# One attention layer on one core: loop over head pairs written out, a second order of events, weight split on GpSimd

## The chip, the core and the metric

The kernel runs on one core of a Trainium2 chip. The metric is device microseconds from the start to the end of one execution; lower is better. All numbers ahead of the result belong to the kernel before.

## What is computed

One sequence of 2048 positions with 128 features goes through a layer norm, 16-head causal attention with 64 features a head, a residual, a second layer norm, and a linear layer with ternary weights on activations rounded to 8 bits. All inputs and outputs are float32.

```python
q = (ln(x) @ Wq), k = (ln(x) @ Wk), v = (ln(x) @ Wv)      # 16 heads of 64
logits = q k^T / 8, causal;  attn = softmax(logits);  x = x + (attn v) @ Wo + bo
y = round(ln(x) / s) clipped to +-127, times s            # s = max(act_scale, 1e-5)
out = x + y @ (W_ternary - 1)^T + bias
```

## The kernel before, in words

**Units and items.** Heads are taken two at a time: eight pairs. The 2048 queries form four blocks of 512. A *unit* is one (block b, tile j of 128 keys), j up to the diagonal: 4 + 8 + 12 + 16 = 40 units a pair. For a unit TensorE makes the scores of both heads, keys in partitions (L600 with the rounded parts of q and k, L603 with what the rounding left and with the row maxima, which are subtracted in the same product), ScalarE takes the exponential (L725), GpSimd masks the diagonal tile (L1088), and TensorE multiplies by v (L621). The sum over keys is kept on the side: GpSimd adds `probs` tiles into `acc` (L1109, L1113), and in blocks 2 and 3 VectorE does so for the second head (L864, L868). The row maxima come first, from 80 *items* a pair: TensorE makes logits with queries in partitions (L584) into two PSUM tiles `max_ps`, and VectorE reduces them (L835, L840, and L843 on the diagonal). Items run 44 ahead of the units, so an item cannot be made before the one two back has been reduced.

**Events.** What is done once a block stands in the table `EVENTS`, by unit number: the projections "k" and "q" of the next pair (TensorE L504 to L506, three products each since both operands are split in a rounded and a rest part; then ScalarE writes the rounded parts, L693 and L694; then VectorE subtracts them to get the rest parts, L787 twice), "v" of the next two pairs in odd pairs, "shift" (the row maxima turned, L532), "sum" (the sums over keys, L536 and L537, inverted by VectorE in L810, L814 and L818, and multiplied onto the output of attention in L826) and "out" (the product with Wo, L557, which VectorE adds to `yT`, L798). All events share one PSUM tile, `misc`. So before TensorE starts an event it waits until the previous one in the table has been drained, whatever kind it was.

**The order in a step.** A step is one unit. TensorE in an odd step does two items, the scores, then the event; in an even step the scores, two items, the values of two units (L621 eight times, four matmuls in two passes), then the event. VectorE in step s first handles the event of step s-1, then its two items, then the sum into `acc` (function `unit`), then the division. A "sum" event is spread between the items.

**The weights.** `split_weights` (L878, L880) splits the next pair's weights on VectorE behind the items of unit 7: q and k (128x256) for an odd pair, q, k and v (128x512) for an even one. The event at unit 8, a "k", needs them.

**The loop.** `all_steps` runs pairs 0 to 5 as three turns of a loop of two pairs each (80 steps from unit 8 of pair 0); pairs 6 and 7 are written out. In the loop each wait's number comes from a register (line L160). Inside the loop body the last instruction of a turn on TensorE is the "shift" of unit 7. What runs before the loop is the list `BEFORE`.

**Carriers.** A one-element instruction stands in front of each diagonal mask on GpSimd (L1087) and in front of 64 diagonal items on VectorE (L842). Nobody reads what they write.

Of the kernel before, what the change touches and what calls it, by code (L numbers as in the profile page):

```python
# [53 lines left out]
P = 128  # L54
# [11 lines left out]
FIRST = 8  # L66
SHARED = {2, 3}
# [18 lines left out]
    2: ("sum", -1, 3), 4: ("out", -1, 3), 6: ("sum", 0, 0), 7: ("shift", 0, 2), 8: ("k", 1, 0), 9: ("k", 1, 1),  # L86
# [8 lines left out]
    19: ("qturn", 0, 0), 20: ("prod", 0, 0), 25: ("qturn", 0, 1), 27: ("prod", 0, 1), 37: ("qturn", 0, 2),  # L95
# [28 lines left out]
class Pair:  # L124


    def __init__(self, off, i=None):
        self.off, self.i = off, i

    def __add__(self, n):  # L130
        return Pair(self.off + n, self.i)

    @property
    def parity(self):
        return self.off % 2

    @property
    def exists(self):
        return self.off >= 0 and (self.i is not None or self.off < PAIRS)

    @property
    def is_last(self):
        return self.i is None and self.off == PAIRS - 1

    @property
    def index(self):
        return self.off if self.i is None else self.i * 2 + self.off

    def count(self, per_pair, c):

        least = per_pair * self.off + c
        if self.i is None:
            return least if least > 0 else None
        assert least > 0, (per_pair, self.off, c)
        return self.i * (2 * per_pair) + least
# [41 lines left out]
def build(nc, x, wq, wk, wv, wo, bo, tw, fbias, ascale, out):  # L197
    with ExitStack() as ctx:
# [6 lines left out]
        def sem(name):  # L205
# [34 lines left out]
        columns = sb("columns", [P, 8])  # L240

        eps, bo_sb, scale_sb, scale_used, per_scale, carrier, pool_carrier, warm = (
            columns[:, n:n + 1] for n in range(8))
# [99 lines left out]

        def lows(kind, pair, arg):
# [25 lines left out]
        def bank(kind, pair, arg):  # L370
            first = pair.i is None and pair.off == 0
            return o_ps if first and (kind, arg) in BESIDE else misc

        def item_bank(pair, k):

            if pair.i is None and pair.off == 0 and k in EARLY_ITEMS:
# [3 lines left out]
        def event_gone(pe, kind, pair, arg):  # L380

            if pair.i is None and pair.off == 0 and (kind, arg) in POOL_HELPS:
# [780 lines left out]
```

## Time and profile before

| | us |
|---|---|
| median of 3 runs (lowest, highest) | 977.53 (974.75, 978.46) |
| the profiled execution, its own time | 977.08 |
| its span, first to last instruction | 975.4 |
| mean granted TensorE clock, share of full | 0.973 |

| engine | busy us | share of the span |
|---|---|---|
| TensorE (PE) | 876.2 | 90% |
| its weight loads (PEld) | 504.2 | 52% |
| VectorE (DVE) | 793.6 | 81% |
| ScalarE (ACT) | 417.0 | 43% |
| GpSimd (POOL) | 521.5 | 53% |

The span lies 1.7 us inside the profiled execution's own time. A matmul's record overlaps the next one's: the distance between two starts says what one costs, the length does not. In the profile SP is the engine that issues DMAs.

### The profile page before, as it was taken

How to read it: one execution, taken by the hardware profiler on the slowest of the kernel's cores; microseconds unless marked ns; L12 is line 12 of the kernel's file. 1: busy time of each engine (PE TensorE's matmuls, PEld its weight loads, DVE VectorE, ACT ScalarE, POOL GpSimd, SP SyncE). 2: the span in 40 equal slices, each digit the busy share in tenths (PEclk: the TensorE clock that was granted, in tenths of full speed). 3: DMA queues.
4: the chain of work that ended last, by engine and by line, in shares of the span. 5: the costliest groups of instructions: out<-in, count | busy, mean ns of one | idle time of the engine just before them, and what ended most of it. 6: DMA issues, size and time to landing. Idle time of an engine off the chain costs nothing.

```text
span 975.4 us, 15744 instructions
## 1 busy us (share of the span) xinstructions
PE 876.2 (90%) x3929; PEld 504.2 (52%) x3929; DVE 793.6 (81%) x1849; ACT 417.0 (43%) x605; POOL 521.5 (53%) x588
## 2 busy tenths in 40 slices
PE   4787999999998999999998999999999999998883
PEld 2443554555564554555654455555655554554542
DVE  7557889879877698888877698888887898869885
ACT  2532543345543444445543444344543444433551
POOL 6534454664456454664447453774447554763570
PEclk9979999999999999999999999999999999998995
DMA  3100121111000111111101111010101111000000
GB/s 89 33 22 2 36 45 44 24 30 33 12 6 21 36 44 44 23 30 23 23 1 24 36 36 53 12 41 23 23 1 23 25 45 44 18 16 1 22 1 22
DMA packets 27928, 26.48 MB, mean 27 GB/s; under 512 B 11200, under 2 KB 19136, under 8 KB 27328
## 3 DMA queue, kind: packets, MB, share of 16 engines
q1 hardware_dynamic: 27840, 25.46, 10.5%
q8 instruction: 37, 0.61, 0.3%
q14 instruction: 51, 0.42, 0.1%
HBM read 3.28 MB, written 1.05 MB: 4 GB/s over the span
## 4 chain that ended last, share of the span: by engine, by line
PE 63%; DVE 14%; issue 9%; POOL 5%; ACT 3%; DVEq 0%; POOLq 0%; ACTq 0%
PE o_ps L621 20%; PE max L584 11%; PE st L600 9%; PE st L603 9%; PE misc L557 3%; DVE part_max L835 3%; POOL acc L1113 2%; PE misc L536 2%; PE misc L504 2%; POOL acc L1109 1%; ACT probs L725 1%; DVE o_norm L826 1%; DVE acc L868 1%; PE misc L517 1%; POOL probs L1088 1%
## 5 line engine op out<-in xcount | busy, mean ns | idle before, releaser
L1113 POOL TENSOR_TENSOR acc<-acc,probs 128x512 f32<-128x512 f32 (+5 forms) x256 | 344.5, 1346 | 242.9 <-ACT probs L725 223.0
L725 ACT ACTIVATE probs<-st 128x1024 f32<-128x1024 f32 (+1 forms) x320 | 280.5, 896 | 357.7 <-PE st L603 342.3
L835 DVE TENSOR_REDUCE part_max<-max 128x1 f32<-128x512 f32 x384 | 254.3, 682 | 50.3 <-PE max L584 47.3
L621 PE MATMUL o_ps<-probs,v 128*64 128x512 f32 (+3 forms) x1280 | 277.5, 549 | 8.2 <-POOL probs L1088 7.0
L868 DVE TENSOR_TENSOR acc<-acc,probs 128x512 f32<-128x512 f32 (+1 forms) x192 | 156.6, 816 | 2.6 <-ACT probs L725 0.7
L621 PEld LDWEIGHTS o_ps<-probs,v 128*64 128x64 f32 x1280 | 75.1, 137 | 139.8 <-issue 90.6
L1109 POOL TENSOR_TENSOR acc<-probs 128x512 f32<-128x512 f32 (+2 forms) x32 | 54.0, 1688 | 95.4 <-ACT probs L725 95.4
L840 DVE TENSOR_REDUCE part_max<-max 128x1 f32<-128x256 f32 (+1 forms) x188 | 76.6, 408 | 11.9 <-PE max L584 11.7
L1087 POOL TENSOR_TENSOR columns<-columns 128x1 f32<-128x1 f32 x128 | 42.4, 331 | 71.0 <-ACT probs L725 68.9
L843 DVE CUSTOM_DVE_ANT_0 junk<-max,mask_qk 128x128 f32<-128x128 f32 x252 | 71.0, 282 | 3.8 <-issue 3.0
L600 PE MATMUL st<-qx_0a,kx_0a 128*128 128x512 f32 (+2 forms) x160 | 63.5, 397 | 7.1 <-issue 5.7
L584 PE MATMUL max<-kx_1b,qx_1b 128*128 128x512 f32 (+2 forms) x160 | 54.4, 415 | 12.8 <-DVE part_max L835 12.7
L600 PE MATMUL st<-qx_1a,kx_1a 128*128 128x512 f32 (+2 forms) x160 | 63.6, 397 | 1.6 <-ACT probs L725 1.6
L584 PE MATMUL max<-kx_0a,qx_0a 128*128 128x512 f32 (+2 forms) x158 | 54.2, 416 | 10.3 <-DVE part_max L835 8.3
L584 PE MATMUL max<-kx_0b,qx_0b 128*128 128x512 f32 (+2 forms) x158 | 54.0, 414 | 8.8 <-DVE part_max L835 7.4
L600 PE MATMUL st<-qx_0b,kx_0b 128*128 128x512 f32 (+2 forms) x160 | 59.1, 370 | 0.0
L600 PE MATMUL st<-qx_1b,kx_1b 128*128 128x512 f32 (+2 forms) x160 | 58.6, 366 | 0.0
L1088 POOL TENSOR_SCALAR_AFFINE_SELECT probs<-probs 128x256 f32<-128x256 f32 x128 | 55.5, 434 | 0.0
L584 PE MATMUL max<-kx_1a,qx_1a 128*128 128x512 f32 (+2 forms) x160 | 53.0, 405 | 1.0 <-DVE part_max L835 0.7
L584 PEld LDWEIGHTS max<-kx_1b,qx_1b 128*128 128x128 f32 x160 | 28.5, 189 | 43.5 <-DVE part_max L835 25.1
L584 PEld LDWEIGHTS max<-kx_0b,qx_0b 128*128 128x128 f32 x158 | 28.2, 189 | 35.5 <-DVE part_max L835 22.0
L826 DVE TENSOR_TENSOR o_norm<-o_raw,recip 128x512 f32<-128x512 f32 x32 | 45.8, 1432 | 0.3
(161 smaller groups left out, 1401.1 us busy)
## 6 DMA issues: line engine op xcount, KB each, us to landing
v<-xn SPq DMA_DIRECT2D x4, 1024.0 KB, 4.6
kx_0a<-kx_0a SPq DMA_DIRECT2D x16, 128.0 KB, 2.2
kx_0b<-kx_0b SPq DMA_DIRECT2D x16, 128.0 KB, 2.3
kx_1a<-kx_1a SPq DMA_DIRECT2D x16, 128.0 KB, 2.3
kx_1b<-kx_1b SPq DMA_DIRECT2D x16, 128.0 KB, 2.3
x_sb<-in_L_attn_x SPq DMA_DIRECT2D x4, 256.0 KB, 3.5
qy_0a<-qx_0a SPq DMA_DIRECT2D x8, 128.0 KB, 2.2
qy_0b<-qx_0b SPq DMA_DIRECT2D x8, 128.0 KB, 2.3
```

Source lines behind the costliest of these rows:

```text
L584: pe.matmul(to[:, 0:w], qx[pair.parity][h][:, BLOCK * b + P * r:BLOCK * b + P * (r + 1)], kx[pair.parity][h][:, BLOCK * ch:BLOCK * ch + w] ...
L600: pe.matmul(to[:, c0:BLOCK], kx[pair.parity][h][:, keys], qx[pair.parity][h][:, BLOCK * b + c0:BLOCK * (b + 1)], start=True, stop=False, s ...
L603: mm = pe.matmul(to[:, c0:BLOCK], ky[pair.parity][h][:, keys], qy[b % 2][h][:, c0:BLOCK], start=False, stop=True, skip_group_check=True)
L621: mm = pe.matmul(o_ps[HEAD * h:HEAD * (h + 1), c0:BLOCK], v_sb[pair.parity][:, j, HEAD * h:HEAD * (h + 1)], probs[u % RING][:, h, c0:BLOCK ...
L725: act.activation(probs[u % RING][:, :, c0:BLOCK], st_ps[u % 2][:, :, c0:BLOCK], ACT.Exp, scale=SCALE).then_inc(probs_done, 1)
L835: dve.tensor_reduce(part_max[:, b, row, ch:ch + 1], logits[:, :], AX.X, ALU.max).then_inc(max_taken, 1)
L840: dve.tensor_reduce(part_max[:, b, row, b:b + 1], logits[:, 0:P * r], AX.X, ALU.max)
L843: dve.tensor_tensor_reduce(out=junk[row % 2][:, :], in0=logits[:, P * r:P * (r + 1)], in1=mask_qk[:, :], scale=1.0, scalar=LOWEST, op0=ALU ...
L868: dve.tensor_tensor(to[:, c0:BLOCK], to[:, c0:BLOCK], probs[u % RING][:, B, c0:BLOCK], ALU.add).then_inc(acc_shared, 1)
L1088: pool.affine_select(out=tile, in_=tile, compare_op=ALU.is_ge, fill=0.0, base=0, pattern=[[0, 2], [1, P]], channel_multiplier=-1).then_inc ...
L1109: pool.tensor_tensor(to[:, :, c0:BLOCK], probs[(u - 1) % RING][:, heads, c0:BLOCK], probs[u % RING][:, heads, c0:BLOCK], ALU.add).then_inc ...
L1113: pool.tensor_tensor(to[:, :, c0:BLOCK], to[:, :, c0:BLOCK], probs[u % RING][:, heads, c0:BLOCK], ALU.add).then_inc(acc_pool, 1)
```

## The change

Five things are done at once.

1. The loop is gone: all eight pairs are written out, with constants where registers stood.
2. Both carriers are gone.
3. `split_weights` leaves VectorE, but for pair 0. GpSimd does it: pair 1's behind unit 7 in `BEFORE`, and that of pair n+2 behind the sum of unit 35 of pair n.
4. On VectorE, in an odd step, a "k", "q" or "out" of the step before is handled behind the two items instead of ahead of them.
5. The table: k1 moves from unit 9 to 11, out1 from 17 to 18, the shift behind it from 18 to 19, k3 from 19 to 21, out2 from 29 to 30, the shift behind it from 30 to 31, and v5 from 31 to 29. In the last pair the first block's "qturn" and "prod" go from 19 and 20 to 21 and 22.

```diff
+SPLIT = 35
 EVENTS = {
...
-    17: ("out", 0, 1), 18: ("shift", 0, 3), 19: ("k", 1, 3), 20: ("v", 1, 1), 22: ("v", 1, 2),
+    18: ("out", 0, 1), 19: ("shift", 0, 3), 20: ("v", 1, 1), 21: ("k", 1, 3), 22: ("v", 1, 2),
...
-    29: ("out", 0, 2), 30: ("shift", 1, 1), 31: ("v", 1, 5), 32: ("v", 1, 6), 34: ("v", 1, 7),
+    29: ("v", 1, 5), 30: ("out", 0, 2), 31: ("shift", 1, 1), 32: ("v", 1, 6), 34: ("v", 1, 7),
...
-        def all_steps(eng, step):
-            with eng.Fori(0, PAIRS // 2 - 1) as i:
-                for off in range(2):
-                    for s in range(FIRST, FIRST + UNITS):
-                        step(Pair(off, i), s)
...
+        def all_steps(step):
+            for n in range(PAIRS):
+                for s in range(FIRST, FIRST + UNITS if n < PAIRS - 1 else max(LAST_EVENTS) + 2):
+                    step(Pair(n), s)
@@ vector, item
-                    else:
-                        dve.memset(carrier[:, :], 0.0)
@@ vector, unit
-                if u == FIRST - 1 and (now + 1).exists and now.exists:
-                    split_weights(now + 1)
@@ vector, step
+                    elif s % 2 and kind in ("k", "q", "out"):
+                        behind = [(kind, of, arg)]
...
                 for k in items[1:]:
                     item(*k)
+                for e in behind:
+                    event(*e)
@@ gpsimd, mask_diagonal
-                pool.tensor_tensor(pool_carrier, eps, eps, ALU.add)
@@ gpsimd
+                    if e[1] == FIRST - 1:
+                        split_weights(pool, Pair(1))
...
+                if u == SPLIT and (now + 2).exists:
+                    split_weights(pool, now + 2)
```

**VectorE, steps 9 to 11 of an even pair.** The first stretch is the program before, in pair 6: the subtractions of k0 have just begun (two L787), then the items of step 9, the subtractions of k1, the items of step 10, those of q0.

```order
L787 TENSOR_TENSOR ky_1a<-misc,kx_1a 64x512
L787 TENSOR_TENSOR ky_1b<-misc,kx_1b 64x512
L835 TENSOR_REDUCE part_max<-max 128x1
L840 TENSOR_REDUCE part_max<-max 128x1
L843 ISA junk,part_max<-max,mask_qk 128x128
L843 ISA part_max 128x1
L787 TENSOR_TENSOR ky_1a<-misc,kx_1a 64x512
L787 TENSOR_TENSOR ky_1b<-misc,kx_1b 64x512
L835 TENSOR_REDUCE part_max<-max 128x1 x2
L787 TENSOR_TENSOR qx_1a<-misc,qx_1a 64x512
L787 TENSOR_TENSOR qx_1b<-misc,qx_1b 64x512
```

The changed program at the same place in pair 0 (L841 there is L843 here).

```order
L787 TENSOR_TENSOR ky_1a<-misc,kx_1a 64x512
L787 TENSOR_TENSOR ky_1b<-misc,kx_1b 64x512
L835 TENSOR_REDUCE part_max<-max 128x1 x3
L841 ISA junk,part_max<-max,mask_qk 128x128
L841 ISA part_max 128x1
L787 TENSOR_TENSOR qx_1a<-misc,qx_1a 64x512
L787 TENSOR_TENSOR qx_1b<-misc,qx_1b 64x512
L787 TENSOR_TENSOR ky_1a<-misc,kx_1a 64x512
L787 TENSOR_TENSOR ky_1b<-misc,kx_1b 64x512
```

The subtractions of k0 stand behind the items of step 9, those of q0 behind the items of step 11, and k1's follow q0's at once, ahead of the items of step 12.

**TensorE, around the third "out" of pair 6.** Before, from the "out" to the "shift" behind it:

```order
L557 MATMUL misc<-o_norm,wo 128x512
L600 MATMUL st<-qx_0a,kx_0a 128x512
L603 MATMUL st<-qy_1a,ky_0a 128x512
L600 MATMUL st<-qx_0b,kx_0b 128x512
L603 MATMUL st<-qy_1b,ky_0b 128x512
L584 MATMUL max<-kx_1a,qx_1a 128x512 x2
L621 MATMUL o_ps<-probs,v 64x512 x4
L532 MATMUL misc<-ident,row_max 8x128
```

In the changed program (L558 and L533 are L557 and L532 here):

```order
L558 MATMUL misc<-o_norm,wo 128x512
L584 MATMUL max<-kx_1a,qx_1a 128x256
L584 MATMUL max<-kx_1a,qx_1a 128x512
L600 MATMUL st<-qx_0a,kx_0a 128x512
L603 MATMUL st<-qy_1a,ky_0a 128x512
L600 MATMUL st<-qx_0b,kx_0b 128x512
L603 MATMUL st<-qy_1b,ky_0b 128x512
L533 MATMUL misc<-ident,row_max 8x128
```

Eight values matmuls stood between the two events; now two items and four scores do.

**GpSimd, units 35 and 36 of pair 0 in the changed program** (L1100 and L1075 are L1113 and L1088 here; the first row holds units 26 to 35):

```order
L1100 TENSOR_TENSOR acc<-acc,probs 128x512 x10
L348 CAST w_split<-w_raw 128x512
L350 TENSOR_TENSOR w_split<-w_raw,w_split 128x512
L1075 AFFINE_SELECT probs<-probs 128x2x128
L1100 TENSOR_TENSOR acc<-acc,probs 128x512
L1075 AFFINE_SELECT probs<-probs 128x2x128
```

The cast and the subtraction of the weights stand between the sum of unit 35 and the mask of unit 36.

## Rows read from the trace of the kernel before

**Rows 1.** The page, busy time by engine.

```profile
PE 876.2 (90%) x3929; PEld 504.2 (52%) x3929; DVE 793.6 (81%) x1849; ACT 417.0 (43%) x605; POOL 521.5 (53%) x588
```

**Rows 2.** L536, windows around the first "sum" of pairs 2 to 7: lengths (ns), first to last start.

```profile
L536 PE MATMUL misc<-acc,ones x2: 592/592/592, 307.6 to 308.1; 128*64 128x512 f32 x2
...
L536 PE MATMUL misc<-acc,ones x2: 592/592/592, 420.2 to 420.6; 128*64 128x512 f32 x2
...
L536 PE MATMUL misc<-acc,ones x2: 592/592/592, 530.9 to 531.4; 128*64 128x512 f32 x2
...
L536 PE MATMUL misc<-acc,ones x2: 592/592/592, 642.4 to 642.8; 128*64 128x512 f32 x2
...
L536 PE MATMUL misc<-acc,ones x2: 592/592/592, 753.1 to 753.5; 128*64 128x512 f32 x2
...
L536 PE MATMUL misc<-acc,ones x2: 592/592/592, 859.3 to 859.7; 128*64 128x512 f32 x2
```

**Rows 3.** Timeline, TensorE at the loop's second turn: start us, us, what, idle before.

```profile
313.07 0.79 PE L600 MATMUL st<-qx_0a,kx_0a 128*128 128x512 f32 x1 [2.79 <-issue]
...
315.93 3.56 PE L621 MATMUL o_ps<-probs,v 128*64 128x512 f32 x8
```

**Rows 4.** Timeline, the same values matmuls in pair 6, written out.

```profile
757.07 1.94 PE L621 MATMUL o_ps<-probs,v 128*64 128x512 f32 x8
```

**Rows 5.** Timeline, steps 7 to 9 of pair 6.

```profile
756.95 0.42 DVE L880 TENSOR_TENSOR w_split<-w_raw,w_split 128x256 fp32r<-128x256 f32 x1
...
756.96 2.63 POOL L1113 TENSOR_TENSOR acc<-acc,probs 128x1024 f32<-128x1024 f32 x1 [0.79 <-ACT probs L725]
...
757.29 2.86 DVE L826 TENSOR_TENSOR o_norm<-o_raw,recip 128x512 f32<-128x512 f32 x1
...
760.80 1.09 PE L584 MATMUL max<-kx_0a,qx_0a 128*128 128x512 f32 x2 [0.88 <-DVE part_max L835]
```

**Rows 6.** Timeline, the same place in an odd pair.

```profile
203.59 0.68 DVE L826 TENSOR_TENSOR o_norm<-o_raw,recip 128x512 f32<-128x512 f32 x1
...
203.72 0.50 PE L504 MATMUL misc<-xT_hi,w_split 128*128 128x512 f32 x1 [0.88 <-DVE w_split L880]
```

**Rows 7.** Timeline, end of the part before the loop.

```profile
88.09 1.83 DVE L878 CAST w_split<-w_raw 128x256 fp32r<-128x256 f32 x1
...
91.13 0.66 PE L584 MATMUL max<-kx_0a,qx_0a 128*128 128x384 f32 x1 [2.30 <-DVE part_max L835]
```

**Rows 8.** Timeline, steps 10 to 12 of pair 6.

```profile
766.84 0.40 PE L506 MATMUL misc<-xT_hi,w_split 128*128 128x512 f32 x1
...
767.78 0.28 PE L603 MATMUL st<-qy_1b,ky_0b 128*128 128x256 f32 x1
...
768.59 0.69 DVE L787 TENSOR_TENSOR qx_1b<-misc,qx_1b 64x512 fp32r<-64x512 f32 x1
...
769.31 0.69 DVE L835 TENSOR_REDUCE part_max<-max 128x1 f32<-128x512 f32 x1
...
770.06 0.83 PE L584 MATMUL max<-kx_0b,qx_0b 128*128 128x512 f32 x2 [1.07 <-DVE part_max L835]
```

**Rows 9.** Timeline, steps 28 and 29 of pair 5.

```profile
708.58 0.68 DVE L868 TENSOR_TENSOR acc<-acc,probs 128x512 f32<-128x512 f32 x1
...
709.75 0.39 PE L603 MATMUL st<-qy_1b,ky_1b 128*128 128x512 f32 x1
...
710.00 0.69 DVE L787 TENSOR_TENSOR qx_0b<-misc,qx_0b 64x512 fp32r<-64x512 f32 x1
...
710.75 1.12 PE L557 MATMUL misc<-o_norm,wo 128*128 128x512 f32 x2 [0.61 <-DVE qx_0b L787]
```

**Rows 10.** Groups by line and form on GpSimd: busy, mean ns, idle before.

```profile
L1113 POOL TENSOR_TENSOR acc<-acc,probs 128x512 f32<-128x512 f32 x160 | 223.6, 1398 | 216.5 <-ACT probs L725 208.9 <-POOL probs L1088 3.9 <-POOL acc L1113 0.4
...
L1087 POOL TENSOR_TENSOR columns<-columns 128x1 f32<-128x1 f32 x128 | 42.4, 331 | 71.0 <-ACT probs L725 68.9 <-issue 1.5
```

**Rows 11.** Timeline, TensorE's values at the end of pair 6.

```profile
853.44 0.44 PE L621 MATMUL o_ps<-probs,v 128*64 128x128 f32 x4 [0.42 <-POOL probs L1088]
```

More of the change, by code:

```diff
@@ L124, with __init__, is_first @@
 class Pair:
-    def __init__(self, off, i=None):
-        self.off, self.i = off, i
+    def __init__(self, index):
+        self.index = index
     def __add__(self, n):
-        return Pair(self.off + n, self.i)
+        return Pair(self.index + n)
     @property
     def parity(self):
-        return self.off % 2
+        return self.index % 2
     @property
     def exists(self):
-        return self.off >= 0 and (self.i is not None or self.off < PAIRS)
+        return 0 <= self.index < PAIRS
+    @property
+    def is_first(self):
+        return self.index == 0
     @property
     def is_last(self):
[L143 to L147, printed above, removed]
+        return self.index == PAIRS - 1
     def count(self, per_pair, c):
[L151 to L155, printed above, removed]
+        value = per_pair * self.index + c
+        return value if value > 0 else None
 def wait(eng, sem, value):
@@ L239, in build @@
         fix = sb("fix", [P, TILES])
-        columns = sb("columns", [P, 8])
-        eps, bo_sb, scale_sb, scale_used, per_scale, carrier, pool_carrier, warm = (
-            columns[:, n:n + 1] for n in range(8))
+        columns = sb("columns", [P, 6])
+        eps, bo_sb, scale_sb, scale_used, per_scale, warm = (columns[:, n:n + 1] for n in range(6))
         fbias_sb = sb("fbias_sb", [P, DIM])
@@ L342, in normalise, with split_weights @@
             return ins
+        def split_weights(eng, pair):
+            wait(eng, wraw_in, pair.count(40, 40 if pair.parity else 48))
+            wait(eng, filled["q"], pair.count(BLOCKS, 0))
+            if not pair.parity:
+                wait(eng, filled["v"], pair.count(TILES // 4, 0))
+            n = slice(0, 2) if pair.parity else slice(0, 4)
+            eng.tensor_copy(w_split[:, HI, n, :], w_raw[:, n, :]).then_inc(w_hi, 1)
+            wait(eng, w_hi, pair.count(1, 1))
+            eng.tensor_tensor(w_split[:, LO, n, :], w_raw[:, n, :], w_split[:, HI, n, :].bitcast(F32),
+                              ALU.subtract).then_inc(w_done, 1)
         def lows(kind, pair, arg):
@@ L370, in bank @@
         def bank(kind, pair, arg):
-            first = pair.i is None and pair.off == 0
-            return o_ps if first and (kind, arg) in BESIDE else misc
+            return o_ps if pair.is_first and (kind, arg) in BESIDE else misc
         def item_bank(pair, k):
-            if pair.i is None and pair.off == 0 and k in EARLY_ITEMS:
+            if pair.is_first and k in EARLY_ITEMS:
                 return (max_ps[0], max_ps[1], st_ps[0][:, 0, :], st_ps[0][:, 1, :])[k % 4], 4
@@ L380, in event_gone @@
         def event_gone(pe, kind, pair, arg):
-            if pair.i is None and pair.off == 0 and (kind, arg) in POOL_HELPS:
+            if pair.is_first and (kind, arg) in POOL_HELPS:
                 pe.wait_ge(spare_full, POOL_HELPS.index((kind, arg)) + 1)
@@ L486, in step @@
                     move_v(now)
-                if u == 0 and now.exists and not (now.i is None and now.off == 0):
+                if u == 0 and now.exists and not now.is_first:
                     fill_qy(now, 1)
             out_dram = out.rearrange("o (t p) d -> p (o t) d", p=P)
-            all_steps(sp, step)
+            all_steps(step)
             sp.wait_ge(out_done, 16 * BLOCKS)
@@ L571, in wo_loads @@
             def wo_loads(pair):
-                n = pair.off // 2 + 1
-                return 16 * n if pair.i is None else pair.i * 16 + 16 * n
+                return 16 * (pair.index // 2 + 1)
             def item(pair, k):
@@ L774, in step @@
                     event(kind, of, arg)
-            all_steps(act, step)
+            all_steps(step)
         @block.vector
@@ L792, in event @@
                         add_attention(arg)
-                    elif pair.i is None and pair.off == PAIRS - 2:
+                    elif pair.index == PAIRS - 2:
                         dve.scalar_tensor_tensor(out=yT[:, at], in0=misc[:, :], scalar=bo_sb, in1=yT[:, at],
```

36 lines of the change are left out of this document (10 added, 26 removed), and 2 rows, old and new, of the table EVENTS.

## Prediction

> **What bounds the kernel now.** I read the page first, then the starts of each pair's first "sum", then the timeline of TensorE and VectorE step by step. TensorE is busy 90% of the span and VectorE 81% [rows 1]. They are coupled closely: an item of TensorE waits until VectorE has reduced the one two back, and every event waits until its predecessor has left the one tile `misc`. So neither runs alone, and the time is TensorE's work plus the places where it stands still for VectorE. The first "sum" of a pair gives the length of each pair [rows 2]: 112.6 us for pair 2, 110.7 for pair 3, 111.5 for pair 4, 110.7 for pair 5, 106.2 for pair 6. An odd pair also makes eight "v", so it is the longer one by right. Pairs 2 and 4 have the same work as pair 6. They differ in one thing: pair 6 is written out, while pairs 2 and 4 begin with the loop's jump back.
>
> **The jump back.** The first matmul behind it comes after an idle time of 2.79 us, which no semaphore explains [rows 3]. After that TensorE runs slower: eight values matmuls take 3.56 us, against 1.94 at the same place in pair 6 [rows 3, 4]. At half the granted clock (1.2 in place of 2.4 GHz) that is what it would be. Both together are the difference between the pairs: 112.6 - 106.2 = 6.4 and 111.5 - 106.2 = 5.3. Written out, both turns should go: **-11.7 us**. The entry into the loop is taken below. Bounds are 9 (if fetching straight code costs something) and 12. Cover: none, TensorE is idle there.
>
> **Entry.** In the part before the loop VectorE's cast of pair 1's weights takes 1.83 us and TensorE then waits 2.30 us for an item [rows 7]. The cast goes to GpSimd, behind the sum of unit 7, and is wanted only at step 8. I take **-3**, bounds -2.3 and -4 (if the slower clock behind the wait goes too).
>
> **Carriers.** GpSimd's 128 take 42.4 us of its time [rows 10], but it has that to spare; it counts only where values wait for a mask, 0.42 us at the end of pair 6 [rows 11], of which a carrier of 0.33 us can be most. VectorE's 64 are shorter. **-1**, bounds 0 and -3.
>
> **Weights off VectorE.** In step 7 the subtraction of weights (0.42 us) stands ahead of the division L826. GpSimd's sum starts at 756.96, L826 at 757.29, and L826 takes 2.86 us, ending just behind GpSimd's sum (756.96 + 2.63 = 759.59) [rows 5]. The same L826 takes 0.68 when it has no such neighbour [rows 6]. So L826 is held while GpSimd reads. Without the cast and the subtraction ahead of it, L826 would start at about 756.7, ahead of GpSimd's sum by 0.3 us, and be done at 757.4: VectorE is free 2.8 us earlier in each pair. TensorE now waits 0.88 us for an item there [rows 5], and in odd pairs 0.88 us for the weights themselves [rows 6]. What of the 2.8 us reaches TensorE is between 0.9 and 2.8 a pair; I take 1.5, near the row that shows a wait, since the rest only makes VectorE idle. Seven pairs: **-10.5**, bounds -6.3 and -20. Late next is the drain of `misc`.
>
> The Trainium skill (SBUF — State Buffer, Who interferes with whom) says that VectorE with two SBUF inputs and GpSimd reading SBUF exclude each other for a whole instruction, and that whoever issues first wins. By that rule, if GpSimd's sum still came first, this term would shrink to the 0.7 us of moved work, 4 us in all; the trace agrees with the rule (2.86 against 0.68 us). The same rule speaks against the change at unit 35, where the split now holds VectorE's L868 up.
>
> **The split on GpSimd.** A 128x512 operation takes 1.40 us there [rows 10], so cast and subtraction take at most 2.8 us for four parts (behind pairs 0, 2, 4) and 1.4 for two (behind 1, 3, 5). Queued behind them is the mask of unit 36, for which the values of step 38 wait, some 5 us later; they already wait 0.42 us at such a place in the next block [rows 11]. Bounds: 0, and 3 x 2.8 + 3 x 1.4 = 12.6 us. I take 1 us in the three large ones: **+3**. The wait for `w_done` at step 8 has 12 steps in hand and costs nothing.
>
> **Order and table.** What goes: VectorE no longer waits for ScalarE's rounded parts ahead of an item, which costs TensorE 1.07 us at step 12 [rows 8]; out2 no longer follows q3 at once, 0.61 us [rows 9]; out1 no longer follows k2 at once, where I take 0.5. That is 2.2 us a pair, 15 in all. What comes is a wait for `misc` in odd steps, since now the drain stands behind two items:
> - k1 in step 11, behind q0 of step 10. TensorE has scores done at 767.78 + 0.12 = 767.9. VectorE can take the items from 767.4, 2 x 0.69 us, then q0's subtractions, 2 x 0.69: 770.2 [rows 8]. Wait 2.3; one of the items is a short one, so 2.2.
> - v5 in step 29 of odd pairs, behind q3 of step 28. TensorE is ready at 709.75 + 0.23 = 710.0. L868 ends at 709.26, items and subtractions take 2.8 more: 712.1 [rows 9]. Wait 2.1.
> - q1 in step 13 behind out0, and the shifts in steps 19 and 31 behind out1 and out2. From the end of the event TensorE needs 1.5 us for items and scores (708.26 + 0.23 to 710.0 [rows 9]); VectorE needs 0.3 + 3 x 0.69 = 2.4. Wait 0.9, three times.
>
> So 2.2 + 2.7 = 4.9 us a pair, seven times, and 2.1 in three odd pairs: 40.6 us. Less the 15 that go, the upper end is **+25**. The lower end is -15: no new wait at all, if VectorE is ahead everywhere. I take **+16**, nearer the upper end because each piece stands on rows of its own place, but a third off: a wait of TensorE lets VectorE catch up, and of the later waits for items some then vanish. Behind a waiting event on TensorE stand the scores of the next step, and so ScalarE and GpSimd too. SP's queue sees the doubling of k1 two steps later and that of k3 two steps later, both well ahead of their readers (the next pair's items begin at step 18 with block 0 alone): nothing. The last pair has no k, q or v to be late, its "qturn" moves by two steps within idle time: nothing, bound 1 us either way.
>
> **The sum.** -11.7 - 3 - 1 - 10.5 + 3 + 16 = -7.2 us. The profiled execution took 977.1 (span 975.4 and 1.7 around it), the median is 977.5, so 977.5 - 7.2 = 970.3: I forecast **970 us**.
>
> **Rivals.**
> 1. *The new waits are mostly hidden.* Then order and table cost between -5 and +8 and the time is about 950 to 961. For it: VectorE has 2.8 us more a pair in the very stretch. Against: the waits I replayed are chains of VectorE's own work behind one event, not backlog. Chance 0.13.
> 2. *Break-even.* The new waits cost their full 25 us, or GpSimd's sum keeps coming first in step 7 and L826 stays held (+6): 970.3 + 9 = 979, or 976. For it: the margin at L826 is only 0.3 us. Chance 0.25, range 973 to 982.
> 3. *Slower: the clock.* A still TensorE loses its clock. The jump back shows it: the gap was about 3 us and the pair lost 6.4 [rows 2, 3], so the slower clock cost another 3. If the waits of k1 (seven times 2.2 us) and v5 (three times 2.1) are long enough, each costs 1 to 3 us on top: 10 to 30 us, so 980 to 1000. [...] Against: the waits of 0.88 and 1.07 us in pair 6 have no such sequel [rows 5, 8]. Chance 0.17, mostly 982 to 990.
> 4. *Written out is not free.* Straight code must be fetched as well, and the program is larger. If each pair cost a stall as a turn does now, the 11.7 us would not come: 982. Against: pairs 6 and 7 are written out and pair 6 is the shortest. Chance 0.08, with whatever else makes it slower.
>
> **How the numbers follow.** A measurement here tells from no change what is over 0.5%, 4.9 us. The forecast (963 to 972.6) has chance 0.37; with rival 1 that makes faster 0.50. Rival 2 is "same", 0.25. Rivals 3 and 4 are "slower", 0.25. The range leaves out the lower half of rival 1 and the upper part of rivals 3 and 4: 951 to 987. The forecast's own range is 962 to 977.
>
> **What would show it.** Pairs 2 and 4 close to pair 6 in length and no idle time of TensorE near 2.8 us: the loop. L826 at 0.7 us in step 7: the relief. TensorE waiting for `misc` at k1 (behind qx, about 2.2 us) and at v5, and at L533 behind `yT`: the table. The mask of units 36 and 37 late behind the cast on GpSimd: the split. Granted clock 1.00 in the middle pairs, or rival 3 is true. The forecast is wrong if the even pairs stay above 109 us, or if the waits behind L787 on TensorE add up to less than 10 us or more than 35.

## The result and the profile after

The changed kernel takes **992.12 us** (988.50 to 997.22, 4 runs) against 978.00 before on the same chip: ratio **1.0155**, 95% interval 1.0104 to 1.0205. It is slower by 1 to 2%; I had forecast 970, in a range of 951 to 987.

The page of the profiled execution (997.22 us, the longest of the four; span 995.5): busy time by engine, then 40 slices of the span.

```profile
PE 887.4 (89%) x3929; PEld 513.7 (52%) x3929; DVE 769.1 (77%) x1771; ACT 416.4 (42%) x605; POOL 507.0 (51%) x474
...
PE   4778899989899899989899899989999899997883
...
PEclk8879999999999999999999999999999999999886
```

TensorE has as many instructions as before and is busy 11 us longer [rows 1]; VectorE is busy 24.5 us less, and the end comes later all the same. The first "sum" of pairs 1 to 7, by windows on its line (L537 is L536 of before; last pair of numbers: first to last start), as [rows 2] have it:

```profile
L537 PE MATMUL misc<-acc,ones x2: 592/592/592, 199.4 to 199.8; 128*64 128x512 f32 x2
...
L537 PE MATMUL misc<-acc,ones x2: 592/592/592, 315.4 to 315.8; 128*64 128x512 f32 x2
...
L537 PE MATMUL misc<-acc,ones x2: 592/592/592, 424.7 to 425.1; 128*64 128x512 f32 x2
...
L537 PE MATMUL misc<-acc,ones x2: 592/592/592, 540.7 to 541.1; 128*64 128x512 f32 x2
...
L537 PE MATMUL misc<-acc,ones x2: 592/592/592, 650.0 to 650.4; 128*64 128x512 f32 x2
...
L537 PE MATMUL misc<-acc,ones x2: 592/592/592, 766.0 to 766.4; 128*64 128x512 f32 x2
...
L537 PE MATMUL misc<-acc,ones x2: 592/592/592, 874.3 to 874.7; 128*64 128x512 f32 x2
```

Odd pairs take 116.0 us (110.7 before), even ones 109.3 (112.6 and 111.5, with the jump back in them), pair 6 takes 108.3 (106.2). From the last of these starts to the end of the span it is 121.2 us, before 116.1. Pair 6 was written out in both, so something besides the loop got worse. The last pair makes no k, q or v for a next pair, so it isn't only these either.

The waits of TensorE over the whole program: destination, line, who was waited for; us in total, times, longest.

```profile
PE max L584 <- DVE part_max L835: 19.6, 24, 3.7
PE misc L563 <- DVE v L937: 12.9, 2, 8.3
...
PE misc L533 <- DVE yT L798: 10.0, 12, 1.1
PE misc L505 <- DVE qx_1b L787: 7.8, 4, 2.0
PE misc L518 <- DVE qx_0b L787: 6.3, 3, 2.1
PE misc L505 <- DVE qx_0b L787: 5.9, 3, 2.0
...
PE misc L505 <- DVE yT L798: 5.1, 6, 0.9
```

L505 behind qx is k1 (13.7 us), L518 is v5 (6.3), L533 behind yT are the two shifts (10.0), L505 behind yT is q1 (5.1): 35.1 us of new waits, where my replay gave 40.6. What follows such a wait of 2 us is in the timeline of TensorE at k1 in pair 3 (start us, us, what, idle before):

```profile
439.03 0.50 PE L505 MATMUL misc<-xT_hi,w_split 128*128 128x512 f32 x1 [1.95 <-DVE qx_0b L787]
439.37 0.39 PE L506 MATMUL misc<-xT_lo,w_split 128*128 128x512 f32 x1
...
441.38 1.05 PE L584 MATMUL max<-kx_1b,qx_1b 128*128 128x512 f32 x2
442.37 1.37 PE L621 MATMUL o_ps<-probs,v 128*64 128x256 f32 x8
```

and in windows of 1 us there (busy us of PE, PEld, DVE, ACT, POOL, then the granted clock):

```profile
438.00:439.00 1.00, 0.00 (x0) 0.00 (x0) 0.97 (x2) 0.00 (x0) 0.92 (x3) 1.00 0.00 0
439.00:440.00 1.00, 0.97 (x4) 0.84 (x5) 0.00 (x0) 0.00 (x0) 0.24 (x1) 1.00 0.00 0
440.00:441.00 1.00, 1.00 (x4) 0.73 (x4) 0.36 (x1) 0.94 (x2) 0.00 (x0) 0.50 0.00 0
441.00:442.00 1.00, 1.00 (x4) 0.62 (x2) 0.99 (x2) 0.60 (x2) 0.00 (x0) 0.50 0.00 0
442.00:443.00 1.00, 1.00 (x6) 0.45 (x6) 0.97 (x3) 0.64 (x1) 0.00 (x0) 0.50 0.55 127
443.00:444.00 1.00, 1.00 (x9) 0.60 (x6) 0.35 (x1) 0.21 (x1) 0.00 (x0) 0.79 0.60 135
```

TensorE stands still, resumes at 439.0, and from 440 to beyond 443 it is granted 0.50, which is 1.2 GHz; two item matmuls take 1.05 us where others take 0.6. Between the first "sum" of pair 1 and that of pair 7 there are nine such stretches of some 3.4 us, behind k1 in each pair and behind v5 in each odd one.

What I expected of the relief of VectorE is there too. At step 7 of pair 3 the division starts 0.03 us ahead of GpSimd's sum and takes 0.69 us, against 2.86 in [rows 5], where it started 0.33 us behind it; VectorE is done early and then has nothing to do:

```profile
428.34 0.69 DVE L826 TENSOR_TENSOR o_norm<-o_raw,recip 128x512 f32<-128x512 f32 x1
...
431.76 0.69 DVE L835 TENSOR_REDUCE part_max<-max 128x1 f32<-128x512 f32 x1 [1.53 <-PE max L584]
```

### The profile page after: what moved, and what is told of

The parts are those of the page before. It is cut to its first block, busy times and chain, and to the rows that moved or that the text cites. A ratio compares the mean times of both kernels' runs of the same rounds, so it can differ in the third digit from the quotient of the medians.

```text
span 995.5 us, 13023 instructions
## 1 busy us (share of the span) xinstructions
PE 887.4 (89%) x3929; PEld 513.7 (52%) x3929; DVE 769.1 (77%) x1771; ACT 416.4 (42%) x605; POOL 507.0 (51%) x474
## 3 DMA queue, kind: packets, MB, share of 16 engines
HBM read 3.28 MB, written 1.05 MB: 4 GB/s over the span
## 4 chain that ended last, share of the span: by engine, by line
PE 49%; DVE 25%; issue 14%; POOL 8%; ACT 4%; DMA 0%; POOLq 0%; DVEq 0%; ACTq 0%
PE o_ps L621 14%; PE max L584 10%; PE st L603 7%; PE st L600 7%; POOL acc L1100 6%; DVE part_max L835 5%; DVE acc L866 3%; DVE junk L841 2%; PE misc L558 2%; DVE part_max L840 2%; ACT probs L725 2%; PE misc L505 2%; DVE acc L862 1%; PE misc L537 1%; DVE yT L798 1%
## 5 line engine op out<-in xcount | busy, mean ns | idle before, releaser
L1100 POOL TENSOR_TENSOR acc<-acc,probs 128x512 f32<-128x512 f32 (+5 forms) x256 | 349.5, 1365 | 255.5 <-ACT probs L725 240.0
L621 PE MATMUL o_ps<-probs,v 128*64 128x512 f32 (+3 forms) x1280 | 283.5, 562 | 5.5 <-POOL probs L1075 4.9
L866 DVE TENSOR_TENSOR acc<-acc,probs 128x512 f32<-128x512 f32 (+1 forms) x192 | 152.3, 793 | 5.6 <-POOL probs L1075 3.8
L621 PEld LDWEIGHTS o_ps<-probs,v 128*64 128x64 f32 x1280 | 79.3, 142 | 143.9 <-issue 97.0
L1096 POOL TENSOR_TENSOR acc<-probs 128x512 f32<-128x512 f32 (+2 forms) x32 | 54.5, 1703 | 121.0 <-ACT probs L725 121.0
L1075 POOL TENSOR_SCALAR_AFFINE_SELECT probs<-probs 128x256 f32<-128x256 f32 x128 | 60.2, 470 | 69.1 <-ACT probs L725 66.8
L841 DVE CUSTOM_DVE_ANT_0 junk<-max,mask_qk 128x128 f32<-128x128 f32 x252 | 70.5, 280 | 16.4 <-PE max L584 15.1
L584 PE MATMUL max<-kx_0b,qx_0b 128*128 128x512 f32 (+2 forms) x158 | 56.3, 427 | 6.0 <-DVE part_max L835 4.5
L600 PE MATMUL st<-qx_0a,kx_0a 128*128 128x512 f32 (+2 forms) x160 | 60.5, 378 | 0.0
L505 PE MATMUL misc<-xT_hi,w_split 128*128 128x512 f32 x61 | 29.6, 485 | 23.0 <-DVE qx_1b L787 7.8
L810 DVE STREAM_TRANSPOSE recip<-misc 128x512 f32<-128x512 f32 x32 | 22.8, 713 | 29.1 <-PE misc L538 29.1
```

The costliest lines, as they stand in the source:

```text
L584: pe.matmul(to[:, 0:w], qx[pair.parity][h][:, BLOCK * b + P * r:BLOCK * b + P * (r + 1)], kx[pair.parity][h][:, BLOCK * ch:BLOCK * ch + w] ...
L600: pe.matmul(to[:, c0:BLOCK], kx[pair.parity][h][:, keys], qx[pair.parity][h][:, BLOCK * b + c0:BLOCK * (b + 1)], start=True, stop=False, s ...
L621: mm = pe.matmul(o_ps[HEAD * h:HEAD * (h + 1), c0:BLOCK], v_sb[pair.parity][:, j, HEAD * h:HEAD * (h + 1)], probs[u % RING][:, h, c0:BLOCK ...
L841: dve.tensor_tensor_reduce(out=junk[row % 2][:, :], in0=logits[:, P * r:P * (r + 1)], in1=mask_qk[:, :], scale=1.0, scalar=LOWEST, op0=ALU ...
L866: dve.tensor_tensor(to[:, c0:BLOCK], to[:, c0:BLOCK], probs[u % RING][:, B, c0:BLOCK], ALU.add).then_inc(acc_shared, 1)
L1075: pool.affine_select(out=tile, in_=tile, compare_op=ALU.is_ge, fill=0.0, base=0, pattern=[[0, 2], [1, P]], channel_multiplier=-1).then_inc ...
```

## The experiments

Fourteen kernels, in four sets; those of a set share a chip and its runs of the kernel before. Times of one and the same kernel scatter by some 10 us (the kernel before: 973.7 to 983.5; table_old: 986.4 to 998.8), and in the profiles a good part of that lies ahead of the first "sum", whose start goes from 76.9 to 83.6 us with no order in it. So beside the median each row has the time from the first "sum" to the end of the span (in the trace: span less the start of the first "sum"). It comes from one profiled execution a kernel, so its own scatter was not measured. In pairs 1 to 6 it is small: pairs of the same work agree within 0.2 us in most kernels. In the last pair it is not: the kernel before and loop_only have the same work there and take 116.1 and 117.6 us. And it can be larger: the fastest run of last_pair_old (977.0 us) leaves at most 898.4 us if it started no earlier than 76.9, the earliest start seen; its trace has 905.7. Differences of 1 or 2 us in that column are therefore no findings by themselves; the large ones agree with the medians (order and table: 38.3 us by the column, ratios 1.0155 and 0.9764).

| kernel | table | order | split | median us | ratio (95%) | from first sum | pair 0 | pairs 1-6 | last pair |
|---|---|---|---|---|---|---|---|---|---|
| before | old | old | VectorE | 975.9 to 978.3 | 1 | 896.2 | 117.7 | 662.4 | 116.1 |
| changed | new | new | GpSimd | 992.1 | 1.0155 (1.0104-1.0205) | 914.5 | 118.3 | 675.0 | 121.2 |
| loop_only | old | old | VectorE | 964.4 | 0.9867 (0.9834-0.9899) | 884.3 | 116.4 | 650.3 | 117.6 |
| no_carriers | old | old | VectorE | 963.6 | 0.9857 (0.9815-0.9898) | 878.7 | 115.7 | 647.4 | 115.5 |
| both_old | old | old | GpSimd | 955.5 | 0.9764 (0.9727-0.9801) | 876.2 | 114.9 | 644.8 | 116.5 |
| order_old | new | old | GpSimd | 981.2 | 1.0032 (1.0002-1.0061) | 901.8 | 115.7 | 665.1 | 121.0 |
| table_old | old | new | GpSimd | 991.8 | 1.0146 (1.0103-1.0188) | 907.7 | 118.2 | 674.0 | 115.6 |
| fill | new | new | GpSimd | 980.4 | 1.0023 (0.9999-1.0047) | 900.6 | 116.6 | 662.8 | 121.2 |
| outs_behind | new | outs only | GpSimd | 997.1 | 1.0193 (1.0158-1.0227) | 914.6 | 119.7 | 674.1 | 120.8 |
| kq_behind | new | k, q only | GpSimd | 970.2 | 0.9925 (0.9899-0.9951) | 891.5 | 113.9 | 653.7 | 123.9 |
| last_pair_old | new, last pair old | new | GpSimd | 982.4 | 1.0042 (1.0009-1.0074) | 905.7 | 116.6 | 674.6 | 114.6 |
| free_rule | new | rule | GpSimd | 948.2 | 0.9703 (0.9664-0.9742) | 866.6 | 111.8 | 636.4 | 118.4 |
| old_rule | old | rule | GpSimd | 942.5 | 0.9644 (0.9607-0.9681) | 864.1 | 111.8 | 636.5 | 115.7 |
| split_two | old | old | in two | 951.4 | 0.9726 (0.9694-0.9757) | 872.6 | 114.0 | 642.4 | 116.2 |
| rule_last_old | new, last pair old | rule | GpSimd | 943.7 | 0.9672 (0.9642-0.9702) | 863.7 | 111.7 | 636.5 | 115.5 |
| old_rule_split_two | old | rule | in two | **940.6** | 0.9644 (0.9611-0.9677) | 859.4 | 111.1 | 634.0 | 114.3 |

### Which of the five parts costs

**loop_only.** The kernel before with the loop written out; carriers, table, order and split as before.

```diff
-            with eng.Fori(0, PAIRS // 2 - 1) as i:
+            for n in range(PAIRS):
```

> The kernel before with its loop written out and nothing else moved. My theory (the loss is new waits of TensorE for the bank misc, the written-out loop is a real gain): two jumps back and what they queue are gone, 11.7 us, so 966 us (964 to 969), with the even pairs near 106 us and the odd ones near 110.7. If written-out code were itself slower (my rival 4, code not fetched in time), the odd pairs would be longer too and the time 972 to 985.

964.4 us; pairs 1 to 4 take 110.7, 106.1, 110.7, 106.0, so pairs 2 and 4 are 6.5 and 5.5 us shorter. 11.9 us less from the first sum. The loop's term was right, and rival 4 falls: the pairs written out are none of them longer.

**both_old.** The changed kernel with two parts put back.

```diff
-                    elif s % 2 and kind in ("k", "q", "out"):
-                        behind = [(kind, of, arg)]
@@ and EVENTS, LAST_EVENTS as before
```

> The changed kernel with the table of events and the order on VectorE put back: what is left is the loop written out, the carriers gone and the weights split on GpSimd. If the loss lies in order and table: 955 to 966 us, and no wait of about 2 us at k1 or v5. If GpSimd's split is what costs (its masks late for value products and for VectorE's sums): at least 8 us more than the kernel with only the loop written out, so 975 or above.

955.5. Loop, carriers and split together save 20.0 us from the first sum (896.2 - 876.2). The whole loss, and more, lies in order and table: 914.5 - 876.2 = **38.3 us** from the first sum, 30.2 of them in pairs 1 to 6, where both_old's window reads (length, PE busy, PEld, DVE, ACT, POOL busy, granted clock):

```profile
198.50:843.30 644.80, 617.46 (x2858) 360.34 (x2856) 538.86 (x1212) 296.54 (x432) 356.68 (x329) 1.00 0.11 28
```

TensorE is idle for 644.8 - 617.5 = 27.3 us of it; in the changed kernel it is 42.4.

**order_old** and **table_old.** One of the two put back.

```diff
@@ order_old
-                    elif s % 2 and kind in ("k", "q", "out"):
-                        behind = [(kind, of, arg)]
@@ table_old
-    8: ("k", 1, 0), 10: ("q", 1, 0), 11: ("k", 1, 1),
+    8: ("k", 1, 0), 9: ("k", 1, 1), 10: ("q", 1, 0),
...
```

> The changed kernel with only VectorE's order put back (subtractions and drains ahead of the items again), the new table kept. The 2-us waits come, by my theory, from the order: a subtraction put behind two items, with the next event one step later. Then this kernel is 958 to 972 us and the waits for qx_0b at k1 and v5 are under 1.3 us. If the table alone makes the loss, it stays at 985 or above.

> The changed kernel with only the old table put back, the new order kept. In the old table k1 stands one step behind k0 and q1 one behind an out-projection, so by my theory waits of about 2 us stand at k1 (and at out 29 behind q3) here too: 980 to 998 us. If order and table cost only together (the new table was meant to go with the order): above 998. If the order is harmless: 955 to 970.

The table alone costs 901.8 - 876.2 = 25.6 us, the order alone 31.5, both together 38.3. table_old came out as expected: 18 waits of 1.8 to 2.1 us in pairs 1 to 6. For order_old my expectation failed: the waits behind qx did shrink to 1.3 us, and it is still 981.2. Its timeline at step 9 of pair 3 shows why:

```profile
425.27 0.68 DVE L787 TENSOR_TENSOR ky_0a<-misc,kx_0a 64x512 fp32r<-64x512 f32 x1 [1.91 <-ACT kx_0a L693]
...
427.44 0.49 PE L584 MATMUL max<-kx_1b,qx_1b 128*128 128x512 f32 x1 [1.17 <-DVE part_max L835]
...
428.21 0.49 PE L584 MATMUL max<-kx_1b,qx_1b 128*128 128x512 f32 x1 [0.28 <-DVE part_max L841]
...
428.64 3.21 PE L621 MATMUL o_ps<-probs,v 128*64 128x512 f32 x8
```

VectorE sits 1.91 us idle for ScalarE's rounded k0, with two items of step 9 behind it in its queue; TensorE then waits 1.17 and 0.28 us for those items, and behind that the values matmuls take 3.21 us in place of 1.94: the clock again, behind waits hardly longer than the 0.88 and 1.07 us that I had called harmless. In the old table TensorE had an event, k1, in this step. The stretch from the first to the second "sum", in which this place lies, is 2.5 us longer than in both_old (26.5 against 24.0) in the five pairs in which the clock falls there, and 1.0 in the sixth: 13.5 of the 20.3 us by which order_old is longer in pairs 1 to 6.

**no_carriers.** loop_only without the two one-element instructions.

> The kernel with the loop written out (964.4 us) and also without the two carriers, nothing else. My term for them was 1 us (0 to 3): 961 to 965 us; then the split on GpSimd is worth some 8 us, since both together came out at 955.5. If the carriers were worth more (they stand on VectorE ahead of an item that TensorE waits for), 956 to 960, and the split is worth little, as the idle time of VectorE in the trace after would have it.

The median, 963.6, says little (957.6 to 966.5). From the first sum the carriers are worth 5.6 us (884.3 - 878.7). 3.5 of these stand in the stretch from a pair's fourth "sum" to the next pair's first, 0.5 us shorter in each (10.2, then 9.7). 2.1 stand in the last pair, where loop_only takes 1.5 us more than the kernel before for the same instructions, so some 4 us are safer than 5.6. The split is worth 2.5 (878.7 - 876.2), far under the 8 that the medians suggested. By segments between sums the split gains 1.2 us in odd and 0.8 in even pairs around step 7, and gives back 0.4 and 1.1 behind unit 35.

### Waits or the clock behind them

**fill.** The changed kernel with idle matmuls in the two long waits, written into the half of the score tile that the next unit overwrites; the output is untouched.

```diff
+FILL = {("k", 1), ("v", 5)}
+FILLERS = 8
...
+                    if (kind, arg) in FILL and now.exists:
+                        wait(pe, probs_done, now.count(UNITS, u))
+                        for _ in range(FILLERS):
+                            pe.matmul(st_ps[(u + 1) % 2][:, 0, :], xT[HI][:, 0:P], xT[HI][:, 0:BLOCK],
+                                      start=True, stop=True, skip_group_check=True)
                     event(kind, of, arg, prev_event(pair, s))
```

> The changed kernel with eight idle matmuls of 128x512 (1.8 us by [rows 4]'s rate) put on TensorE ahead of the events k 1 and v 5, into the half of the score bank that the next unit overwrites: the waits of 2.0 and 2.1 us are the same for VectorE, but TensorE is busy in them. If part of the loss is TensorE's granted clock, which the trace after shows at 0.50 for some 3.4 us behind each of these waits (9 places in six pairs, at most 1.7 us each), the time falls by 9 to 15 us, to 977 to 983, and the clock's rows behind them read 1.00. If only the waits cost, it stays at 990 to 995.

980.4 us, 13.9 less from the first sum. At k1 of pair 3 the timeline reads:

```profile
433.46 2.00 PE L685 MATMUL st<-xT_hi 128*128 128x512 f32 x8
...
434.12 0.69 DVE L794 TENSOR_TENSOR qx_0a<-misc,qx_0a 64x512 fp32r<-64x512 f32 x1
434.82 0.69 DVE L794 TENSOR_TENSOR qx_0b<-misc,qx_0b 64x512 fp32r<-64x512 f32 x1
435.57 0.50 PE L507 MATMUL misc<-xT_hi,w_split 128*128 128x512 f32 x1
```

k1 still starts when qx_0b is done. The same books can be made over pairs 1 to 6, one window from the first "sum" of pair 1 to that of pair 7 (length, PE busy, PEld, DVE, ACT, POOL busy, granted clock). The changed kernel, then fill:

```profile
199.30:874.30 675.00, 632.55 (x2858) 366.06 (x2856) 539.75 (x1212) 296.50 (x432) 356.24 (x329) 0.98 0.11 26
```

```profile
199.90:862.60 662.70, 636.62 (x2930) 372.00 (x2928) 540.47 (x1212) 296.27 (x432) 356.48 (x329) 1.00 0.11 27
```

Idle time is 675.0 - 632.6 = 42.4 us in the one. In the other it is 26.1, and its 72 additional matmuls, 0.23 us each (the record of eight, 2.00, less the 0.39 of a single one, is seven starts), fill 16.6: 42.7. So the waits are unchanged; what went are 12.2 us in which the same matmuls ran slow, and 1.7 more in pair 0. That is rival 3's mechanism, measured at these waits: **13.9 of the 38.3 us** (by the ratios to before, 1.0155 and 1.0023, 12.9).

**outs_behind** and **kq_behind.** The new order for one kind of event alone.

```diff
@@ outs_behind
-                    elif s % 2 and kind in ("k", "q", "out"):
+                    elif s % 2 and kind == "out":
@@ kq_behind
-                    elif s % 2 and kind in ("k", "q", "out"):
+                    elif s % 2 and kind in ("k", "q"):
```

> The changed kernel in which VectorE puts only the drains of out-projections behind the odd step's items; the subtractions of q and k go ahead of them as before. The waits at k1 and v5 shrink to 1.3 and 0.6 us, those of the shifts and of q1 stay. My theory (the long waits and the clock behind them are the larger part): 978 to 985 us. Rival (the shifts' and q1's waits, 15 us in the trace, are the loss): 988 to 995.

> The mirror of the last: only the subtractions of q and k behind the items, the out-projections' drains ahead of them. The waits of 2.0 us at k1 and 2.1 at v5 stay, with the clock at 0.50 behind them; those of the shifts and of q1 go. My theory: 985 to 991 us; the rival: 976 to 982.

Both missed, and the wrong way round: 997.1, above what even the rival gave, and 970.2, below it. My theory, that the 2-us waits are the larger part, falls in that form. With the new table and from the first sum: neither kind behind 901.8, k and q alone 891.5, outs alone 914.6, all 914.5. Putting k and q behind *gains* 10 us although its nine waits of 2 us are all there and the clock falls behind six of them. I put this down to step 9, where nothing waits for k0 and the items are early; the next set tests it. Behind k1 in pair 3 the clock does not fall, and the two item matmuls take their 0.6 us:

```profile
424.56 0.50 PE L505 MATMUL misc<-xT_hi,w_split 128*128 128x512 f32 x1 [1.95 <-DVE qx_0b L787]
...
426.26 0.61 PE L584 MATMUL max<-kx_1b,qx_1b 128*128 128x512 f32 x2
```

Putting the outs behind costs 13 (23 where k and q are behind already), and in outs_behind the clock reads under 1.00 in a single place of pairs 1 to 6. A loss needs no clock: shifts and q1 simply wait, 11.7 us in 18 places, 0.9 at the longest.

### A rule that tells the good moves from the bad

**free_rule.** A subtraction or drain goes behind the items only where TensorE has no event in that step, that is, where nobody waits for `misc`: k0, k2 and the out-projection of step 4, in even pairs also q3 (they have no v5), and in the last pair, which has no k, q or v, the first and third out-projection.

```diff
-                    elif s % 2 and kind in ("k", "q", "out"):
+                    elif s % 2 and kind in ("k", "q", "out") and not events_at(pair, s):
```

> The changed kernel in which VectorE puts a subtraction or drain behind the items only where TensorE has no event in that step (so behind nothing that waits for it): k0, k2 and the out-projection at step 4. The waits at k1, v5, q1 and the shifts shrink to the 1.3, 0.6 and less of the old order, the wait of 1.17 us of the item behind k0's subtraction in step 9, and the granted clock of 0.50 behind it, go. If waits and clock are the cause: 964 to 974 us. If the table costs by itself (as the kernel with the old order, 981 us, left open): 977 or above.

948.2 us, better than I gave it: 866.6 from the first sum, 48 less than the changed kernel and 35 less than order_old. The timeline at step 9 of pair 3, to be set beside that of order_old:

```profile
408.36 0.69 DVE L835 TENSOR_REDUCE part_max<-max 128x1 f32<-128x512 f32 x1 [1.53 <-PE max L584]
...
409.58 0.69 PE L584 MATMUL max<-kx_1b,qx_1b 128*128 128x512 f32 x2
409.64 0.08 DVE L841 DVE_READ_ACCUMULATOR2_ANT part_max<- 128x1 f32 x1
409.64 0.68 DVE L787 TENSOR_TENSOR ky_0a<-misc,kx_0a 64x512 fp32r<-64x512 f32 x1
410.20 1.77 PE L621 MATMUL o_ps<-probs,v 128*64 128x512 f32 x8
```

VectorE reduces the items while ScalarE rounds k0, and the subtraction comes when its data is there. TensorE waits for nothing.

**old_rule** and **rule_last_old.** The rule with the old table (there it touches q0 and the out-projection of step 4 only, and in the last pair the first out-projection), and with the new table everywhere but in the last pair.

> The same rule with the old table: behind the items go q0's subtractions and the out-projection of step 4 alone. The kernel with old table and old order is 955.5 us. By the waits, q0's subtraction made the items of step 11 late by up to 1 us in each pair: 948 to 955 us. If the order is harmful wherever it is used: 957 or above.

> The changed kernel with the rule (behind the items only where TensorE has no event in that step) and the old table in the last pair. With the rule the two tables gave middle pairs of the same length (108.1 and 104.4 us each), so by my theory the new table's own fault is the last pair alone: from the first column sum to the end 862 to 865 us, as the old table with the rule (864.1), against 866.6 without this edit; time 940 to 945. If something else of the new table costs outside the last pair, 867 or more from the first sum.

942.5, again better than expected, and 943.7. Pairs 1 to 6 take 636.5 us with either table: once no drain is late, the new table costs nothing there. What it costs by itself is the last pair, 118.4 against 115.7 and 115.5.

**last_pair_old.** The changed kernel, old table in the last pair alone.

```diff
+    table = LAST_EARLIER if pair.is_last else EVENTS
-    if u in EVENTS:
-        kind, rel, arg = EVENTS[u]
+    if u in table:
+        kind, rel, arg = table[u]
```

> The changed kernel whose last pair alone uses the old table (its out-projections, shift and first quantised block one or two steps earlier); pairs 0 to 6 keep the new one. In the traces the last pair takes 121 to 124 us with the new table and 116 to 117 with the old one, in either order. If that is the table's work, this kernel is 4 to 7 us below the changed one: 985 to 988 us. My prediction took the last pair as unchanged; if that was right after all, 991 to 994.

The last pair falls from 121.2 to 114.6 us. In the changed kernel the second block's "qturn" (L563) waits 2.63 us, behind out-projection and quantisation that came later; with the old table it waits 0.19 (its lines are 9 higher):

```profile
928.93 1.12 PE L563 MATMUL misc<-ident,v 128*128 128x128 f32 x4 [2.63 <-DVE xn L802]
...
931.12 0.63 PE L603 MATMUL st<-qy_1b,ky_1b 128*128 128x512 f32 x1
```

```profile
922.79 0.63 PE L572 MATMUL misc<-ident,v 128*128 128x128 f32 x4 [0.19 <-DVE v L946]
...
923.95 0.39 PE L612 MATMUL st<-qy_1b,ky_1b 128*128 128x512 f32 x1
```

So the wait makes 2.4 of the 6.6 us, and behind it the granted clock is 0.50 here too: the scores behind the event take 0.63 us each, in the other 0.39. How the rest divides is open.

### The price of the split

**split_two** and **old_rule_split_two.** With the old table: GpSimd splits q's and k's weights at unit 30 and v's at unit 35.

```diff
-                if u == SPLIT and (now + 2).exists:
-                    split_weights(pool, now + 2)
+                if u == 30 and (now + 2).exists:
+                    split_qk(pool, now + 2)
+                if u == 35 and (now + 2).exists and not now.parity:
+                    split_v(pool, now + 2)
```

> Old table, old order, the split on GpSimd in two parts: q's and k's weights at unit 30, v's at unit 35, where all four stood before the masks of units 36 to 39. In the traces the split at unit 35 lengthens the stretch of units 27 to 42 by 1.1 us in even pairs and 0.4 in odd ones, beside a gain of 0.8 and 1.2 at unit 7. If late masks are that cost: 3 to 5 us less than 955.5, so 950.5 to 953. If it is VectorE's shared port or the adding itself, the cost moves with it: 954 to 957.

> The old table, the rule, and the split on GpSimd in two parts (units 30 and 35). If the two gains are of different waits (q0's subtraction in step 11; the masks of units 36 to 39), they add: 864.1 less 3.6, some 860.5 us from the first column sum, and 937 to 941 us in all. If the shorter stretch around step 11 only moves the wait to the masks, 863 to 865 and 941 to 943.

951.4 us, and 940.6 with the rule: 3.6 and 4.7 us less from the first sum, so the gains add. The waits of the values for a mask, in both_old and then in split_two:

```profile
PE o_ps L621 <- POOL probs L1073: 5.5, 10, 1.0
```

```profile
PE o_ps L634 <- POOL probs L1086: 2.1, 4, 0.9
```

Late masks were most of the cost, 3.4 us of waits for 3.6 of time. How it comes about stands in both_old's timeline of GpSimd, pair 4:

```profile
606.46 0.61 POOL L348 CAST w_split<-w_raw 128x512 fp32r<-128x512 f32 x1
...
607.15 1.61 POOL L350 TENSOR_TENSOR w_split<-w_raw,w_split 128x512 fp32r<-128x512 f32 x1
...
608.72 0.41 POOL L1073 TENSOR_SCALAR_AFFINE_SELECT probs<-probs 128x256 f32<-128x256 f32 x1
...
611.39 0.87 PE L621 MATMUL o_ps<-probs,v 128*64 128x384 f32 x4 [0.95 <-POOL probs L1073]
```

old_rule_split_two is the best kernel of the study from the first sum (859.4 us), and far below both the kernel before and the changed one. Its ratio to before, 0.9644, is that of old_rule as well, so the times alone do not part the two.

## Why the prediction was wrong

By its own steps, measured from the first sum so that the scatter of the start is out (the medians moved by +14.1, forecast -7.2):

| step | I wrote | measured | from |
|---|---|---|---|
| jump back | -11.7 | -11.9 | loop_only |
| carriers | -1 | -5.6 (some 4, less the last pair's scatter) | no_carriers |
| entry, weights off VectorE, split on GpSimd | -3 - 10.5 + 3 | -2.5 | both_old against no_carriers |
| order and table | +16 | +38.3 | changed against both_old |
| sum | -7.2 | +18.3 | |

- **The jump back** was right, to the size: pairs 2 and 4 gave 12.0.
- **Carriers.** I allowed 3 us at most; it is 4 to 5.6, mostly at the start of each pair. Which of the two carriers it is wasn't tried.
- **The weights.** L826 fell to 0.7 us and the relief reached TensorE at 0.8 to 1.2 us a pair (I took 1.5); at unit 35 the split cost 1.1 in even pairs (I took 1) and also 0.4 in odd ones, where I took nothing. The last pair is 1.0 longer, which is within its scatter. The entry, 3 us by my sum, shows as 0.8 in pair 0. The Trainium skill (SBUF — State Buffer, Who interferes with whom) has the operation that issues first hold the port. That agrees with 0.69 us for L826, now issued 0.03 us ahead of GpSimd's sum, and 2.86 when it came 0.33 us behind. The relief came, then, but most of it became idle time of VectorE. (Seven times 0.7 us, my figure for a division still held, are 4.9 and not 4.)
- **Order and table, the step that failed.** The waits were sized well. 35.1 us of new ones appeared where I had replayed 40.6. Of the 15 that were to go, the out-projections behind k and q (8.2 us in both_old) and 6.5 us of waits for items went, and 6.5 us of k1's old waits, which I had not counted. In pairs 1 to 6 TensorE is idle 15.1 us more (42.4 against 27.3). Two terms that I put at nothing failed. First, the clock behind the waits. I set it apart as a rival of 0.17 for waits that are "long enough", while my own replay had k1 at 2.2 us and v5 at 2.1, not far from the 2.79 of the jump back, behind which I had read slow matmuls. The sum thus held the rival's condition and not its price. It is worth 13.9 us by fill, inside the 10 to 30 that I gave it. The evidence I set against it, waits of 0.88 and 1.07 us, was evidence about shorter waits. Second, "the last pair: nothing, bound 1 us either way": its table costs 6.6 us with the new order (last_pair_old) and 2.7 with the rule. I had looked only at the "qturn" in idle time and not at the out-projection and the quantisation that feed it. What is left, 38.3 - 13.9 - 6.6 = 17.8 us, is close to my 16. So the third that I took off for VectorE catching up was about right, or errors in it cancel; no run parts that.
- **The gain inside the new order.** I had 15 us going. With the rule, which drops the long waits, order and table turn from +38.3 to -9.6 us (free_rule, 866.6, against both_old, 876.2), and with the old table to -12.1 (old_rule, 864.1). So the gain was there, somewhat smaller than I took it. But I had it at step 12, behind q0 (1.07 us), and did not see that step 9 holds one as well, VectorE's idle 1.91 us for ScalarE.

The rivals: the first (waits hidden) and the fourth (written-out code) did not happen. Of the second, L826 is not held any more, and what the waits cost lies nearer my 16 us than its 25. The third happened: the sign that I named for it, a granted clock under 1.00 in the middle pairs, is there nine times. The time, 992.1, is inside its 980 to 1000.

## What to carry to other kernels

A drain may be put behind other work only where nobody waits for what it frees in that step: ask of every moved step what the other engine does next, and write that as a condition on the table, not as a parity. When a replay gives waits on TensorE nearly as long as one behind which the trace already shows slow matmuls, the clock belongs into the sum, at its price times the share of places where it falls. A pair of edits that are meant for each other (an order and a table) should be timed as four kernels; here the two alone cost 26 and 31 us and together 38, not their sum, and a part of the order on the old table saved 12.

## What the runs showed of the hardware that I had not expected

- TensorE's clock fell to 0.50 (1.2 GHz) for some 3.4 us at a time behind waits, but the length of the wait does not decide it. In pairs 1 to 6 the changed kernel has nine waits of 1.95 to 2.10 us and falls behind all nine. kq_behind has nine of the same length and falls behind six, table_old 18 of 1.81 to 2.10 us and falls behind six. In order_old it fell in five of six pairs behind 1.17 and 0.28 us close together, in outs_behind at such a place in one of six, and none of the nine single waits of 1.25 to 1.28 us in free_rule was followed by a fall.
- The same waits can go either way within one execution, so a single pair proves little. In order_old the stretch from the first to the second "sum" took 26.5 us in the five pairs with a fall and 25.0 in the one without.
- The fall hits the matmuls behind the event. Where there was one, it came 1.0 to 1.4 us after TensorE had resumed work in the changed kernel (439.0 and 440 above), 0.0 to 0.8 in kq_behind, and 1.3 to 2.0 behind the first of the two waits in order_old.
- Eight idle matmuls in each of these waits kept the clock at 1.00 in pairs 1 to 6, and as they fitted into the waits they cost nothing: 992 us became 980 without any useful work moved.
- GpSimd's cast of 128x512 took 0.61 us and its subtraction of the same size 1.61, 2.2 together (I had taken 1.40 for each from its sums).
